# Three images ahead instead of two, doubled buffers for q, k and V, and an fp16 second feed-forward product in the first stage of a five-block network

## The edit

- `norm` runs three images ahead instead of two (`AHEAD`), so q, k and V of an image are made two iterations before `score` uses them, and one more iteration is written out at the start. `qg`, `km` and `vf` get a second buffer; image n uses buffer n % 2. Score piece 0 waits for the V of the next image, written in the iteration before.
- `run_pairs` replaces `run_steps` in this stage: the loop body holds two images, 13 passes; five iterations are written out before and six after.
- The order in `STEPS` is new.
- SyncE loads images six ahead instead of four and lays the mask rows in both buffers, between the first loads.
- The gelu of each hidden quarter is taken twice, to fp32 and to fp16; VectorE subtracts them to a low fp16 half. fc2 is three fp16 products (high by high, high by low, low by high) after a bias product that replaces GpSimd's row addition: 49 matmuls per image in place of 16 in fp32. Setup splits the fc2 weights into two fp16 halves and loads the bias by another queue.
- GpSimd instead of VectorE zeroes V's buffer.

The core of the diff (the buffer index p in the operands of the score and weigh products, the function signatures and the setup's lines are left out):

```diff
+def run_pairs(engine, steps, ahead, streams):
+
+
+    first, last = -max(ahead.values()), B - 1 - min(ahead.values())
+
+    def iteration(i, k):
+        for stream, step in steps:
+            n = i + ahead[stream]
+            if not isinstance(i, int) or 0 <= n < B:
+                streams[stream](n, step, (k + ahead[stream]) % 2)
+
+    full_from, full_to = 1 - min(ahead.values()), B - max(ahead.values())
+    pairs = (full_to - full_from) // 2
+    for i in range(first, full_from):
+        iteration(i, i)
...
-        STEPS = [("norm", 0), ("merge", 0), ("norm", 1), ("score", 0), ("score", 1), ("shift", 0), ("merge", 1),
-                 ("shift", 1), ("norm", 2), ("wide", 0), ("gate", 0), ("score", 2), ("turn", 0), ("wide", 1),
-                 ("score", 3), ("gate", 1), ("shift", 2), ("gate", 2), ("turn", 1), ("shift", 3), ("gate", 3),
-                 ("weigh", 0), ("wide", 2), ("turn", 2), ("last", 0), ("norm", 3), ("weigh", 1), ("gate", 4),
-                 ("gate", 5), ("gate", 6), ("last", 1), ("last", 2), ("turn", 3), ("wide", 3), ("windows", 0),
-                 ("norm", 4), ("weigh", 2), ("wide", 4), ("wide", 5), ("gate", 7), ("wide", 6), ("wide", 7),
-                 ("windows", 1), ("weigh", 3), ("last", 3), ("gate", 8), ("wide", 8), ("wide", 9), ("norm", 7)]
-
-        AHEAD = {"norm": 2, "score": 1, "shift": 1, "turn": 1, "weigh": 1, "windows": 1, "merge": 0, "wide": 0, "gate": -1, "last": -2}
-
-        LAG = AHEAD["norm"] - AHEAD["wide"]
+        STEPS = [("norm", 0), ("score", 0), ("norm", 1), ("score", 1), ("merge", 0), ("shift", 0), ("shift", 1),
+                 ("norm", 2), ("gate", 0), ("merge", 1), ("wide", 0), ("score", 2), ("score", 3), ("turn", 0),
+                 ("wide", 1), ("gate", 1), ("gate", 2), ("shift", 2), ("turn", 1), ("shift", 3), ("norm", 3),
+                 ("gate", 3), ("weigh", 0), ("last", 0), ("wide", 2), ("turn", 2), ("gate", 4), ("gate", 5),
+                 ("gate", 6), ("last", 1), ("windows", 0), ("norm", 4), ("weigh", 1), ("wide", 3), ("turn", 3),
+                 ("gate", 7), ("wide", 4), ("wide", 5), ("weigh", 2), ("weigh", 3), ("wide", 6), ("wide", 7),
+                 ("last", 2), ("windows", 1), ("gate", 8), ("last", 3), ("norm", 7), ("wide", 8), ("wide", 9)]
+
+        AHEAD = {"norm": 3, "score": 1, "shift": 1, "turn": 1, "weigh": 1, "windows": 1, "merge": 0, "wide": 0, "gate": -1, "last": -2}
+
+        LAG, GAP = AHEAD["norm"] - AHEAD["wide"], AHEAD["norm"] - AHEAD["score"]
+        FETCH = 6
...
+                load(1)
+                sp.wait_ge(zeroed, 1)
+                lay_mask(0)
+                load(2)
+                lay_mask(1)
+                for n in range(3, FETCH):
                     load(n)
...
+                for n in range(2):
+                    load(n + FETCH)
+                    lay_image(n, n)
+                with sp.Fori(1, (B - FETCH) // 2) as j:
+                    for p in range(2):
+                        load(2 * j + (FETCH + p))
+                        lay_image(2 * j + p, p)
+                with sp.Fori((B - FETCH) // 2, B // 2) as j:
+                    for p in range(2):
+                        lay_image(2 * j + p, p)
                 sp.wait_ge(laid, LAID * B)
...
+                    if 4 <= step < 8:
+                        a, tok = quarter(step - 4)
+                        dve.wait_ge(gelued, piece_count(n, 4, step - 4))
+                        nc.vector.tensor_tensor(gll[:, a, tok], gel[:, a, tok], glh[:, a, tok],
+                                                ALU.subtract).then_inc(gl_cut, 1)
                     if step == 9:
-                        dve.wait_ge(biased["fc2"], n + 1)
                         dve.wait_ge(ffn_out, n + 1)
...
-                        if not first(n):
-                            act.wait_ge(weighed, 4 * n)
+                        if not isinstance(n, int) or n >= 2:
+                            act.wait_ge(weighed, 4 * (n - 1))
...
                     if 4 <= step < 8:
                         a, tok = quarter(step - 4)
-                        nc.scalar.activation(gel[:, a, tok], bank(fb + (step + 1) % 2), ACT.Gelu_apprx_tanh,
-                                             bias=net.hid_bias[:, a:a + 1], scale=IWS).then_inc(gelued, 1)
+                        for out in (gel, glh):
+                            ins = nc.scalar.activation(out[:, a, tok], bank(fb + (step + 1) % 2), ACT.Gelu_apprx_tanh,
+                                                       bias=net.hid_bias[:, a:a + 1], scale=IWS)
+                        ins.then_inc(gelued, 1)
...
+                nc.gpsimd.memset(vf[:], 0.0).then_inc(v_zeroed, 1)
+                pool.wait_ge(v_zeroed, 1)
+                for a in range(2):
+                    nc.gpsimd.memset(vf[C * a:C * a + C, :, :, :, a, HD:HD + 1], 1.0).then_inc(v_zeroed, 1)
+                    pool.wait_ge(v_zeroed, 2 + a)
...
                         norm_apply(nc, ln2, n + 1, ww, nc.gpsimd)
                         cut_low(nc, ln2, n + 1, ww, ww["xn"], nc.gpsimd)
-                        add_row(x1[:], x1[:], "fc2")
...
                         if not first(n):
-
-                            pe.wait_ge(exped, 4 * n)
+                            pe.wait_ge(v_taken, n)
+                        if not isinstance(n, int) or n >= GAP:
+                            pe.wait_ge(exped, 4 * (n + 1 - GAP))
...
                     if c == 0:
-                        pe.wait_ge(v_taken, n + 1)
+                        pe.wait_ge(v_taken, min(n + GAP, B) if isinstance(n, int) else n + GAP)
                         pe.wait_ge(laid, LAID * (n + 1))
...
                     if step == 8:
-                        pe.wait_ge(gelued, piece_count(n, 4, 3))
+                        pe.wait_ge(gl_cut, piece_count(n, 4, 3))
+                        nc.tensor.matmul(bank(fb + 1), net.ones16[:, 0:P], over(net.bias[:, BIASES["fc2"]], NT),
+                                         start=True, stop=False, skip_group_check=True)
                         for g in range(NT):
+                            out, tok = bank(fb + 1)[:, C * g:C * g + C], slice(P * g, P * g + P)
                             for a in range(2):
-                                ins = nc.tensor.matmul(bank(fb + 1)[:, C * g:C * g + C], gel[:, a, P * g:P * g + P],
-                                                       net.fc2f[:, a], start=(a == 0), stop=(a == 1),
-                                                       skip_group_check=True)
+                                for part, weight in ((glh, net.fc2h), (glh, net.fc2l), (gll, net.fc2h)):
+                                    ins = nc.tensor.matmul(out, part[:, a, tok], weight[:, a], start=False, stop=False,
+                                                           skip_group_check=True)
                         ins.then_inc(ffn_out, 1)
```

## What the kernel has to compute

```python
h = _ln(x, ln1_g, ln1_b); h = jnp.roll(h, (-s, -s), axis=(1, 2))
win = _window_partition(h, w)                     # 16 windows of 8 x 8 tokens
q, k, v = jnp.split(win @ qkv_w + qkv_b, 3, -1)   # 4 heads of 16
attn = softmax(q k^T * hd**-0.5 + bias + mask)
out = (attn @ v) @ proj_w + proj_b                # windows and roll undone
x = x + out
h2 = _ln(x, ln2_g, ln2_b)
x = x + (gelu(h2 @ fc1_w + fc1_b) @ fc2_w + fc2_b)
# second block, on the same tokens ("pair")
out = ((left + eq) * sum(right, axis=2)) * sigmoid(gate)
x = layer_norm(out @ W_out + b_out + x)
```

## Where the time went without the edit

| | us |
|---|---|
| median of 3 runs (3096.58 to 3099.23) | 3098.32 |
| the profiled execution | 3101.5 |
| its span, first to last instruction | 3099.7 |
| TensorE busy | 2400.5 (77%) |
| VectorE busy | 2226.8 (72%) |
| ScalarE busy | 2062.5 (67%) |
| GpSimd busy | 1779.4 (57%) |
| mean granted TensorE clock | 0.898 of full speed |

### Its profile

The page is one execution under the profiler, slowest core; times in us unless marked ns, Lnnn a source line. Parts: engine busy times, 40 slices in busy tenths (PEclk is TensorE's granted clock), DMA queues, the critical chain, the costliest instruction groups (busy, mean ns, idle before and its releaser), DMA issues. The chain is left out here.

```text
span 3099.7 us, 84963 instructions
## 1 busy us (share of the span) xinstructions
PE 2400.5 (77%) x32700; PEld 1740.8 (56%) x32700; DVE 2226.8 (72%) x3587; ACT 2062.5 (67%) x3648; POOL 1779.4 (57%) x1398
## 2 busy tenths in 40 slices
PE   3688888888887588888855465788888888777777
PEld 2465566565655365555534364567677677644544
DVE  3456555555565499999976714688888888688897
ACT  2466665666665499999952201688888888767776
POOL 2477777767776433323346600689989899833331
PEclk9899988989998699999976656899999999889999
DMA  2111111111110000000000020000000000001011
GB/s 53 39 35 34 41 32 36 37 30 41 33 24 21 8 18 17 15 15 17 18 5 1 0 56 0 7 6 7 5 6 6 5 7 5 6 18 24 20 24 24
DMA packets 144475, 61.59 MB, mean 20 GB/s; under 512 B 118692, under 2 KB 127814, under 8 KB 144390
## 3 DMA queue, kind: packets, MB, share of 16 engines
q1 hardware_dynamic: 139277, 57.60, 8.8%
q10 hardware_dynamic: 4537, 2.80, 0.4%
q0 software_dynamic: 576, 0.01, 0.0%
HBM read 14.14 MB, written 8.39 MB: 7 GB/s over the span
## 5 line engine op out<-in xcount | busy, mean ns | idle before, releaser
L1759 POOL TENSOR_TENSOR a_prl<-a_pr,a_prh 128x1024 f16<-128x1024 f32 x256 | 544.6, 2140 | 37.8 <-ACT a_prh L1736 36.2
L1676 DVE TENSOR_REDUCE a_nmax<-a_ps_a 128x1 f16<-128x1024 f32 x256 | 312.1, 1219 | 29.2 <-PE a_ps_a L1798 27.3
L1112 DVE TENSOR_TENSOR a_exl<-a_ex,a_exh 128x1024 f16<-128x1024 f32 x256 | 310.2, 1234 | 9.6 <-ACT a_exh L1165 7.4
L1159 ACT ACTIVATE a_ex<-a_ps_s,a_shift 128x1024 f32<-128x1024 f32 x256 | 281.7, 1102 | 23.8 <-DVE a_exl L1112 14.9
L1736 ACT ACTIVATE a_prh<-a_pr 128x1024 f16<-128x1024 f32 x256 | 270.6, 1057 | 8.1
L1732 ACT ACTIVATE a_pr<-a_ps_s 128x1024 f32<-128x1024 f32 x256 | 259.5, 1013 | 0.0
L1814 PE MATMUL a_ps_s<-a_qx,a_kh 128*128 128x128 f16 x2048 | 257.8, 220 | 0.0
L1816 PE MATMUL a_ps_s<-a_qm,a_kl 128*128 128x128 f16 x2048 | 257.8, 220 | 0.0
L2061 ACT ACTIVATE f_mixed_s<-f_ps_e,f_gates 128x64 f32<-128x64 f32 x1024 | 213.3, 431 | 41.3 <-PE f_ps_e L390 38.4
L1220 PEld LDWEIGHTS a_ps_o<-a_w_hl,a_exh 128*128 128x128 f16 x2048 | 181.5, 98 | 101.8 <-DVE a_exl L1112 78.0
L113 POOL TENSOR_TENSOR a_w_hl<-a_w_xn,a_w_hl 128x512 f16<-128x512 f32 (+1 forms) x64 | 76.7, 1199 | 273.4 <-ACT a_w_hl L106 273.4
(11 more groups left out here) (334 smaller groups left out, 8448.5 us busy)
## 6 DMA issues: line engine op xcount, KB each, us to landing
tokens<-in_x_dram SPq DMA_DIRECT2D x32, 256.0 KB, 2.8
bl_qg<-bl_qk_high SPq DMA_DIRECT2D x128, 64.0 KB, 2.0
bl_km<-bl_qk_high SPq DMA_DIRECT2D x256, 32.0 KB, 2.0
a_xTb<-a_w_xT SPq DMA_DIRECT2D x64, 128.0 KB
out_dram<-tokens SPq DMA_DIRECT2D x32, 256.0 KB, 2.6
bl_qg<-bl_qk_low SPq DMA_DIRECT2D x64, 64.0 KB, 2.0
bl_km<-bl_qk_low SPq DMA_DIRECT2D x128, 32.0 KB, 2.0
a_qm<-a_qx SPq DMA_DIRECT2D x64, 64.0 KB, 2.1
```

Source lines behind the costliest of these rows:

```text
L1112: nc.vector.tensor_tensor(exl[:, at[2]], ex[:, r], exh[:, at[2]], ALU.subtract).then_inc(low, 1)
L1159: nc.scalar.activation(ex[:, r], ps_s[:, m % 2], ACT.Exp, bias=shift[:], accum_out=rs[at[1]][:, m:m + 1]).then_inc(exped, 1)
L1676: nc.vector.tensor_reduce(nmax[:, g:g + 1], ps_a[:], AX.X, ALU.max, negate=True).then_inc(maxed, 1)
L1759: nc.gpsimd.tensor_tensor(prl[:, r], pr[:, r], prh[:, r], ALU.subtract).then_inc(low, 1)
```

## Forecast, written ahead of the run

A chain through all engines bounds the first stage, 29.60 us per image, forecast 27.6. Stage -61.0, start -10.3, gelus and setup +2.3 sum to -69: 3101.5 becomes 3032.5, as a median 3029 us; range 2974 to 3078.

## Measured

Change in run time: -2.8%.

The changed kernel takes 3012.63 us (median of 3 runs, 3004.54 to 3013.47) against 3098.32: a ratio of 0.9722, with a 95% interval of 0.9702 to 0.9742. The forecast was 3029 us, its range 2974 to 3078. The profiled execution took 3013.47 us with a span of 3011.3, so the span lost 88.4 us. One sentence of the text ahead of the prediction needs mending: six iterations are written out before the loop and five after it, not five and six; the 13 passes are right.

The account below looks back on a forecast made before the run.

Parts of the forecast that it names:

- The chain of GpSimd and its length: First stage, per image: last gelu to windows' low half 2.07, GpSimd in order 15.58, to next gelus' end 10.1; taken as 27.6.
- the 27 to 28 us that were to show the forecast right: Sign in the first stage's trace: x2 starts 27 to 28 us apart if the forecast is right.
- The stall goes: Score and GpSimd's norm: 11.3 us of q,k transfers get over 20 us of cover, so their waits, taken as one, vanish.
- The clock: Rival, first stage: gaps lower TensorE's granted clock to 0.59, giving 34.4 us per image, 3228 us; chance 0.08.
- the walk: The prediction's in-order tracing of one image through the engines in the new order, starting at its last gelu's end.
- x2 and V: Rival: V's copy precedes x2's on ScalarE; if late, GpSimd's 1.81 us wait returns, 29.4 per image, 3076 us; chance 0.10.
- More overlap: Rival, first stage: steps overlap better than the in-order walk, 25.5 us per image, 2974 us; chance 0.11.
- the floor of 19.6: GpSimd's own work per image in the first stage, 20.9 us less one row addition.
- Ends of the stage: First stage: images 29 and 30 without a norm at 24.1 us each; start gains 10.3; last gelus and setup cost 2.3.
- The ramp: Start of the first stage: shorter first waits less an added norm pass and loads, gain 10.3 us (bounds 0 and 18).
- The longer body: Two-image loop: nothing charged; rival that instructions are fetched again at each of 13 returns, 12 us, 3041 us; chance 0.02.

Follow-up runs that it names:

- e2: Changed kernel with only the fp16 gelu, no subtraction, the third fc2 product repeating the high half (gelu's low half left out): 2962.76 us.
- e10: Changed kernel with one GpSimd addition, the tokens' sum of the last norm, moved ahead of the windows' low half: 2993.48 us.
- e5: Changed kernel with GpSimd's three additions of bias rows moved off its chain: 3066.2 us.
- e6: Kernel before the change, with only the two gelus, subtraction and fp16 fc2 products (bias product included): 3078.1 us.
- e3: Changed kernel with the norm two images ahead again, new order, body and two buffers kept: 3065.69 us.
- e8: Changed kernel with V's products alone moved back behind the second feed-forward product: 3110.92 us.
- e11: Kernel with V's products behind the second feed-forward product, plus the same products issued once more ahead of it, nobody waiting for these: 3043.75 us.
- e4: Changed kernel with the old order of steps, norm still three ahead, two buffers, two-image body and fp16 product kept: 3072.81 us.
- e1: Changed kernel with the fp32 second feed-forward product and one gelu per quarter put back, bias product kept: 3032.44 us.

## Review

### Why the prediction was right, and where it was off

- **The chain of GpSimd and its length.** Right in kind, and e2 and e10 bear it out: what lies on it costs its time. (e5 doesn't: there other engines' steps took the place of what was moved.) Forecast 2.07 + 15.58 + 10.1 = 27.75, taken as 27.6; measured 2.09 + 15.07 + 9.50 = 26.66. Two terms were mis-sized, and they are 1.05 of these 1.09 us. Eight gelus were priced at 5.3 as twice four; they start 0.57 apart and take 4.73. The row of four holds a pause that the longer row hasn't: its third gelu began at 521.43, 0.80 behind the second, when TensorE's product for it (521.01, 0.38 us) was done. The second norm's product was priced at its slow value, 1.52, and took 1.04, while x2's low half did stay slow (1.60). Against the 27.6 that is 0.94 us per image, 24 us over 26 images, and the pace fell below the 27 to 28 us that were to show the forecast right.
- **The stall goes.** True in the changed kernel. But the prediction took the transfer's wait and GpSimd's as one stall that the distance of the norm removes. e6 has neither the distance nor the order, and GpSimd's wait is down from 2.81 to 0.87 us: the fp16 product does that part. e3 keeps the transfer's wait (2.53 us), and GpSimd's is gone all the same. What the distance gives in the new order, 53 us from e3 to the changed kernel, shows in the two rows of GpSimd that are 0.7 us shorter and in e3's ten images at a clock of 0.94 or less, 28.73 to 30.72 us each.
- **The clock.** This is the step with luck in it. The prediction had the clock as a rival for a slower kernel, argued against it with TensorE's busy share, and priced the products at the spacing that they have at the full level (0.029 us for 64 columns) without asking what keeps them there. They stayed there: the clock went from 0.90 to 0.98. In e8, which only moves one step of TensorE that the walk had off the path, they often don't, and the pace is 30.09. Between e8 and e11, 2.2 us of the pace go with the clock. The rival's mechanism, gaps that let the clock fall, is what e8 shows, at 3110.92 us and not at 3228.
- **x2 and V.** The rival in which GpSimd waits for x2 did not come (no idle time ahead of 512.87), but only as long as the second product is short and at the full level: 0.88 us came back in e8, in the image shown, and 0.87 in e4, at the lower level; 3.11 in e1, with the fp32 product.
- **More overlap** than the walk allowed is not what happened. 26.66 lies between 27.6 and that rival's 25.5, but by the two sizes above, with GpSimd in the walk's order. The 25.5 itself isn't halfway to the floor of 19.6 either: halfway from 27.6 is 23.6.
- **Ends of the stage.** The images without a norm took 24.64 and 24.29 us (24.1 forecast). The ramp gave 6.4 of the 10.3; the later stages and the setup took 2.7 where 2.3 was set. Sum of all: -61.0 became -84.8, -10.3 became -6.4.
- **The longer body.** No instruction queue is in the view of the DMA queues from 220 to 780 us, 21 images: the rival is out. The Trainium skill (Runtime: NRT & Kernel Launch, Instruction fetch mechanics) has a return to code that isn't held stall on a fetch; here the returns of a two-image body show none.

What stays open: how much of the old kernel's own 29.60 us was its lower clock. Some of it was. In five of the 26 images VectorE waited 6.2 us for the second product in place of 2.9; in the one shown that product, at 1.2 GHz, took 7.07 us in place of 3.76:

```profile
432.57 7.07 PE L914 MATMUL bl_ps<-fc2f,bl_gel 128*128 128x64 f32 x32
```

```profile
439.74 0.69 DVE L619 SCALAR_TENSOR_TENSOR bl_x<-bl_ps,bl_x 128x512 f32<-128x512 f32 x1 [6.17 <-PE bl_ps L914]
```

These five images take 31.05 to 33.44 us; three images right behind them take 27.4, the other 18 on average 29.25. By these rows an estimated 9 us of the 770 from image 2 to image 28 are lost there. Filling TensorE's waits in the kernel before was not tried. Nor is it shown why the clock falls in one image and not in another with the same waits, in e8 or in e3.

### What to carry to other kernels

When several engines share a chain, look at the granted clock of the stretch together with the waits: a step of TensorE that nobody waits for can be worth tens of microseconds by where it stands, because it fills the wait ahead of a product that somebody does wait for. Test a part of a change alone before crediting it, since the fp16 product alone brings 20 us here, the order or the distance behind it 12 or 5, and the two together 65. And an idle stretch of GpSimd is free only where VectorE isn't streaming two operands beside it.

### What the runs showed of the hardware that was not expected

- More matmuls made the kernel faster: 34 products per image more, 3110.92 to 3043.75 us, clock 0.89 to 0.98 (e8, e11). The Trainium skill (TensorE: Matmul & The Clock Gate, Part 1) says that the clock is held down by default and that activity releases it; this pair agrees.
- The length of one wait doesn't decide it. In e8 the same wait of 1.97 us is followed by a product at the full level (0.39 us) in 12 images and by a slower one, mostly 0.61, in 12 others; in e3 one of 2.53 us by a product at 0.39.
- VectorE's subtraction of an fp16 from an fp32 operand, 128 x 512, takes 0.69 us alone and 1.47 to 1.54 beside GpSimd's products of the same size. GpSimd's rows stretch too where VectorE is in a two-operand step (e3, e11): a low half takes 1.58 us in place of 1.15, a product 1.32 in place of 1.04.
- Gelus of 128 x 512 that wait for nothing start 0.57 us apart, though each takes 0.68 to 0.73: eight of them take 4.73. A fourth of a row of four (2.65 / 4 = 0.66) is not the price of one, since that row has the last one's full time and a pause in it.
